# Splitting the score copies of a vision transformer's attention into five, and moving the weight transposes behind a value product

**Profiler page.** The page is one execution under the profiler, slowest core; times in us unless marked ns, Lnnn a source line. Parts: engine busy times, 40 slices in busy tenths (PEclk is TensorE's granted clock), DMA queues, the critical chain, the costliest instruction groups (busy, mean ns, idle before and its releaser), DMA issues. The chain is left out here.

```text
span 756.7 us, 14650 instructions
## 1 busy us (share of the span) xinstructions
PE 722.8 (96%) x5106; PEld 624.0 (82%) x5107; DVE 524.3 (69%) x1094; ACT 387.9 (51%) x752; POOL 122.4 (16%) x162
## 2 busy tenths in 40 slices
PE   7999999999999999999999998999899888999994
PEld 5887897979798897979798886687788788898883
DVE  3377988989898888989898899797822222222664
ACT  1556557474646557474646555522155444453463
POOL 2000000000000000000000000100046566664131
PEclk9999999999999999999999999999999999999998
DMA  9951010010101010010000016100022222220811
GB/s 279 301 172 36 1 53 20 25 47 24 47 24 47 0 44 27 24 35 24 12 24 13 1 48 199 47 11 1 1 66 71 69 70 75 66 67 33 271 65 51
DMA packets 27532, 47.11 MB, mean 62 GB/s; under 512 B 3626, under 2 KB 18768, under 8 KB 27500
## 3 DMA queue, kind: packets, MB, share of 16 engines
q1 hardware_dynamic: 23072, 36.91, 15.3%
q0 software_dynamic: 4224, 9.71, 4.0%
q10 hardware_dynamic: 204, 0.07, 0.1%
HBM read 35.40 MB, written 13.12 MB: 64 GB/s over the span
## 5 line engine op out<-in xcount | busy, mean ns | idle before, releaser
L1260 PE MATMUL ps_S<-attnT,v_sb 128*128 128x128 f32 x704 | 88.2, 279 | 10.8 <-ACT attnT L1567 10.7
L1260 PEld LDWEIGHTS ps_S<-attnT,v_sb 128*128 128x128 f32 x704 | 83.2, 194 | 13.4 <-ACT attnT L1567 13.1
L701 POOL TENSOR_TENSOR rs<-ve,neg_half 111x2 f32<-111x2 f32 x11 | 12.2, 1110 | 457.9 <-DVE ve L1808 457.9
L2143 DVE COPY attnT<-ps_S 128x256 f32<-128x256 f32 x44 | 18.6, 424 | 97.2 <-PE ps_S L1274 52.6
L1716 DVE COPY_PREDICATED table<-bit,table 111x112 f32<-111x112 int16 (+6 forms) x110 | 75.1, 683 | 11.2
L872 PE MATMUL ps_X<-wkv_sb,hT 128*111 128x512 f32 (+1 forms) x176 | 80.5, 598 | 0.0
L916 PE MATMUL ps_X<-oT,wout_sb 128*128 128x222 f32 x320 | 61.9, 351 | 0.0
L916 PEld LDWEIGHTS ps_X<-oT,wout_sb 128*128 128x128 f32 x320 | 60.1, 190 | 0.2 <-issue 0.2
L797 PE MATMUL ps_S<-hT,wq_sb 128*128 128x222 f32 (+1 forms) x320 | 60.0, 345 | 0.0
L872 PEld LDWEIGHTS ps_X<-wkv_sb,hT 128*111 128x111 f32 (+1 forms) x176 | 28.5, 173 | 35.5 <-issue 34.5
L797 PEld LDWEIGHTS ps_S<-hT,wq_sb 128*128 128x128 f32 x320 | 57.6, 189 | 0.1
(11 more groups left out here) (301 smaller groups left out, 1386.3 us busy)
## 6 DMA issues: line engine op xcount, KB each, us to landing
down_sb<-in_x_dram SPq DMA_DIRECT2D x10, 648.0 KB
gu_sb<-y_d SPq DMA_DIRECT2D x8, 512.0 KB, 6.6
h_d<-hT SPq DMA_DIRECT2D x11, 222.0 KB, 2.5
kept<-h_d SPq DMA_DIRECT2D x11, 222.0 KB, 2.6
h_d<-h SPq DMA_DIRECT2D x10, 222.0 KB
wkv_sb<-in_L_attn_Wkv_dram SPq DMA_DIRECT2D x2, 1024.0 KB, 12.4
gu_sb<-in_L_ffn_gate_w_dram SPq DMA_DIRECT2D x2, 1024.0 KB, 10.9
gu_sb<-in_L_ffn_up_w_dram SPq DMA_DIRECT2D x2, 1024.0 KB, 11.7
```

Source lines behind the costliest of these rows:

```text
L1260: mm = nc.tensor.matmul(S[:, i, j * FF + f * P:j * FF + f * P + P], held[:, i, k, j, f * P:f * P + P], xgT[:, i, k], start=(k == 0), stop= ...
```

**Timings so far.**

| what | value |
|---|---|
| time, median of 3 runs | 758.44 us (758.2 to 758.81) |
| time of the profiled execution | 758.44 us |
| its span in the trace | 756.7 us |
| TensorE matmuls busy | 722.8 us (96%) |
| TensorE weight loads busy | 624.0 us (82%) |
| VectorE busy | 524.3 us (69%) |
| ScalarE busy | 387.9 us (51%) |
| GpSimd busy | 122.4 us (16%) |

**Task.**

```python
# per image and head, N = 37 tokens, d = 64
sim = jnp.einsum('bid,bjd->bij', q, k) * scale
G = sigmoid(sim)                       # gates
P = reverse_cumsum(G)                  # distances
E = jnp.einsum('bnc,ct->bnt', q, pos_emb)   # table, looked up at P
attn = softmax(sim + interpolate(E, P))
out = jnp.einsum('bij,bjd->bid', attn, v)
```

**Change tried.** The three overlapping score copies become five. Three go first, with no wait between them: image 1 for rows 32 to 63, image 2 for rows 64 to 110, image 0 for rows 0 to 31. Two small ones follow when the first two are done: image 0 for rows 32 to 36 and image 1 for rows 64 to 73. Each copy still covers all 16 heads. In group 0 of every pair but the first, ScalarE puts the first value copy between the three and the two; in the first pair and in group 1 the five stand together. TensorE now multiplies `values(p, 1, 0)` before it transposes the weights, in all pairs, where only the last pair did so before.

```diff
@@ TensorE, pair(p, ahead, ahead2)
                 for s in range(2):
                     values(p, 0, s)
-                if ahead:
-                    turn_weights(p * 2 - 1, True)
-                    values(p, 1, 0)
-                else:
-                    values(p, 1, 0)
-                    turn_weights(p * 2 - 1, True)
+                values(p, 1, 0)
+                turn_weights(p * 2 - 1, True)
+                if not ahead:
                     turn(0)
                 values(p, 1, 1)
@@ ScalarE
-            def score(p, a):
+            def own(g, a, b, p0, p1, signal):
+                nc.scalar.copy(own_place(a, p0, p1), own_scores(b, p0, p1)).then_inc(signal, 1)
+
+            def score(p, a, step):
...
-                nc.scalar.copy(own_place(a, 0, ROWS), own_scores(2, 0, ROWS)).then_inc(sim_part, 1)
-                act.wait_ge(sim_part, g * 2 + 1)
-                nc.scalar.copy(own_place(a, 0, 2 * TOK), own_scores(1, 0, 2 * TOK)).then_inc(sim_part, 1)
-                act.wait_ge(sim_part, g * 2 + 2)
-                nc.scalar.copy(own_place(a, 0, TOK), own_scores(0, 0, TOK)).then_inc(sim_sb, 2)
+                if step == 0:
...
+                    own(g, a, 1, 32, 64, sim_part)
+                    own(g, a, 2, 64, ROWS, sim_part)
+                    own(g, a, 0, 0, 32, sim_part)
+                elif rows_of(g) == ROWS:
+                    act.wait_ge(sim_part, g * 3 + 2)
+                    own(g, a, 0, 32, TOK, sim_sb)
+                    own(g, a, 1, 64, 2 * TOK, sim_sb)
@@ ScalarE, pair(p, ahead, ahead2)
-                score(p, 0)
+                score(p, 0, 0)
                 values(p, 0, 0)
+                score(p, 0, 1)
                 if not ahead:
                     softmax_exp(p * 2 - 1)
                 gates(p, 0)
...
-                score(p, 1)
+                for step in range(2):
+                    score(p, 1, step)
```

More of the change, by code:

```diff
@@ L1326, in keys @@
                                k_banks[s][:, :2 * COLS].rearrange("p (f a r) -> p f a r", f=2, a=2)).then_inc(k_sb, 1)
-            def score(p, a):
+            def own(g, a, b, p0, p1, signal):
+                nc.scalar.copy(own_place(a, p0, p1), own_scores(b, p0, p1)).then_inc(signal, 1)
+            def score(p, a, step):
                 g = p * 2 + a
[L1331 to L1339, removed]
-                nc.scalar.copy(own_place(a, 0, ROWS), own_scores(2, 0, ROWS)).then_inc(sim_part, 1)
-                act.wait_ge(sim_part, g * 2 + 1)
-                nc.scalar.copy(own_place(a, 0, 2 * TOK), own_scores(1, 0, 2 * TOK)).then_inc(sim_part, 1)
-                act.wait_ge(sim_part, g * 2 + 2)
-                nc.scalar.copy(own_place(a, 0, TOK), own_scores(0, 0, TOK)).then_inc(sim_sb, 2)
+                if step == 0:
+                    act.wait_ge(sim_done, g + 1)
+                    if a == 0 and not first(p) and not last(p):
+                        act.wait_ge(table_sb, g + 1)
+                    if not first(p):
+                        act.wait_ge(logits, g - 1)
+                    if rows_of(g) < ROWS:
+                        nc.scalar.copy(own_place(a, 0, PACKED)[:, :BH], own_scores(0, 0, PACKED)[:, :BH]
+                                       ).then_inc(sim_sb, 2)
+                        return
+                    own(g, a, 1, 32, 64, sim_part)
[5 more added lines that the diff above has]
+                    own(g, a, 1, 64, 2 * TOK, sim_sb)
             def tables_out(p, a):
@@ L1437, in first_pair @@
                     nc.scalar.copy(qT[:, 2 * s:2 * s + 2, :ROWS], of_group(QA_BANKS[s])).then_inc(qa_sb, 1)
-                score(0, 0)
+                for step in range(2):
+                    score(0, 0, step)
                 gates(0, 0)
@@ L1452, in first_pair @@
                 values(0, 1, 1)
-                score(0, 1)
+                for step in range(2):
+                    score(0, 1, step)
                 tables_out(0, 1)
```

**Predicted.** The prediction took TensorE to set the time in the attention pairs. It summed 758.4 us, 0.9 for the first pair and 0.7 for nine middle pairs to 760.0 us, with a range of 757.6 to 761.5 us.

**Effect.** Run time went up by 1.0%.

The changed kernel takes 766.0 us in the median of four runs (765.3 to 767.17), beside 758.51 us (758.2 to 758.81) for the kernel before. The ratio is 1.010, with a 95% interval of 1.0087 to 1.0112. Eleven further runs of the changed kernel took 765.17 to 766.81 us.

What follows compares the result with a forecast made beforehand.

Steps and rivals of the forecast that it cites:

- That only TensorE's waits for ScalarE's copies count: Attention pairs: TensorE, busy all 40 us of a middle window, sets the time; the change counts only where it waits.
- One wait exchanged for another at the first value copy: Middle pair: TensorE's value product waits for the first value copy, which ends 0.15 us later than the transposes' old wait.
- 0 to 0.15 us lost per pair: Middle pairs: net loss on TensorE after exchanging the waits, about 0.7 us over nine pairs.
- the gain of "about 0.1": Middle pairs: TensorE may get about 0.1 us back by transposing without a wait.
- The first pair: First pair: five copies 0.61 us apart end at 30.22, so VectorE's table copy and TensorE come 0.9 us later.
- VectorE's slack: Attention pairs: gates and VectorE delayed about 1.2 us per pair, taken up as VectorE is busy 35 of 40 us.
- The other side: Nine pairs: value copy ready in time, each wins some 0.3 us; time 756.6 us; faster by over 0.2% given 0.13.
- The direction forecast as likeliest: Whole kernel: slower by over 0.2%, given a chance of 0.48, against 0.39 for within 0.2%.

**Why the prediction was wrong.**

The main cause: the two extra score copies cost ScalarE 0.73 us each, although they move 5 and 10 rows, and they push back what stands behind them, until TensorE has to wait for it. Of the 6.8 us lost up to the last group's scores they make about 4.5. The first pair, where VectorE's table copy and behind it TensorE wait for the last score copy, pays 1.38 us. The nine middle pairs pay some 0.24 each, 2.2 in all, because the second value copy, for which TensorE's value product waits, stands behind them: with that copy moved ahead of the gates these pairs fell from 13.20 us to 12.96 between the scores of their two groups. The last pair pays 0.89.

The other 2.3 us is the new order. The value product now waits for the first value copy, and a middle pair that took 12.72 us before keeps 0.24 of its loss in this wait. With TensorE's new order and the three old copies a middle pair took 13.05 us and the whole kernel 761.37 us, against 759.59 for the kernel before on the same chip. By itself the new order so costs 0.33 us a pair rather than 0.24, as three copies that wait for one another let the first value copy end 0.09 us later than three that don't.

**That only TensorE's waits for ScalarE's copies count** held for ten of the eleven pairs. The granted clock was 1.00 in the middle windows, and all of the loss lies in the stretch between a pair's two scores. In the last pair TensorE waits for VectorE.

**One wait exchanged for another at the first value copy** was right in kind, and near in size by luck. The prediction had the product's weight load 6.01 us after the scores begin; it came 6.09 us after them. Two errors nearly cancelled: the copies ahead of it were 0.23 us slower than counted, and the load followed the end of the value copy after 0.05 us where 0.21 had been taken over from the transposes.

**"0 to 0.15 us lost per pair" was the step that failed.** The prediction weighed the old wait against the new one at the first value copy and got about 0.7 us over the nine middle pairs. Measured were 0.48 us a pair and 4.5 in all. Two things were missing.

The second value copy was not in the sum. It ended 7.93 us after the scores before, 0.9 us ahead of the weight load that needs it. Behind two further copies it ended at 9.57, and TensorE waited; this is the 0.24 us that came back when it was moved.

And the gain of "about 0.1" from transposing without a wait didn't come. The transposes still wait for the last score copy, which is now the fifth: their first load follows its end after 0.21 us, before and after. In the changed kernel this hides behind the matmuls of the value product. With the first value copy moved forward, so that the product followed at once, the transposes were held up by the fifth copy and the product's second half by the second value copy, and the pair still took 13.21 us. Nor was there much to win: in the kernel before, the transposes began 5.87 us after the scores, and the earliest that TensorE can go on, seen in the run with the first value copy forward, is 5.75. The first transpose was also followed by the next after 0.18 us rather than 0.10, so the wait that the change set out to remove was worth some 0.2 us a pair, an estimate from these starts.

**The first pair** was right as a mechanism and too small: 0.9 us predicted, 1.38 measured. The prediction put five copies 0.61 us apart, a distance read between a score copy and a value copy. Score copies follow each other at 0.73 us, even without a wait between them; with their waits they had stood 0.75 and 0.80 us apart (242.42, 243.17 and 243.97 in a middle pair). So the waits that the change took away were worth about 0.1 us in three copies, and each copy that it added cost seven times that.

**VectorE's slack** did take up the later gates in the middle pairs, as predicted, though they came 1.5 us later and not 1.2: its wait for TensorE's scores shrank from 1.67 to 0.66 us, and the longer pair gave it the other 0.5. In the last pair there was none, which the sum left out. TensorE waits there for VectorE's weights, its transposes began 9.57 us after the scores rather than 8.67, and with gates later still (the second value copy ahead of them) 10.24. In the kernel before it already waited for them, 0.95 us; in the changed one 1.29.

**The other side**, that the value copy is ready when TensorE wants it and each middle pair wins some 0.3 us, didn't come. Where the first value copy was made ready, by moving it forward, the pair won nothing. The direction forecast as likeliest, slower, was right, and the time was 4.5 us above the range.

The medians are 7.5 us apart and the pairs account for 6.8. The clock explains part of the rest: the runs with a mean granted clock of 0.995 took 758.5 and 758.73 us before and 765.3 and 765.41 after, 6.7 us apart, and of the five slowest runs of the changed kernel none had more than 0.991. Why some runs have a lower granted clock stays open.

By the Trainium skill ("ScalarE: Activation LUTs", What ACT_TABLE_LOAD costs) an ACTIVATE with immediate scale and bias takes 186 ns and 0.833 ns more for each element of a lane, measured there on tiles of 128 rows. An estimate from it for 666 elements is 741 ns, beside 705 ns in the median of the 105 score copies here, of 5 to 47 rows, so the trace is 5% lower and shows that fewer rows save nearly nothing.

**What to carry to other kernels.**

Splitting a copy by partitions adds whole copies: on ScalarE one of 5 rows cost 0.70 us and one of 111 rows 0.72, so taking away two cheap semaphore waits (0.1 us together) doesn't pay for two more instructions (1.46 us). Before removing a wait, ask how much earlier TensorE could go on without it; here it was some 0.2 us. When instructions are added to an engine that has slack, list everything behind them in its row and when another engine needs each; the copy that had 0.9 us to spare was the one that came to set the pair. And read the distance between instructions from the same kind of neighbours, since a gap between two different ones can hide an overlap that the others don't have.

**What the runs showed of the hardware.**

Score copies of 5, 10, 32 and 47 rows all take 702 to 710 ns, and those of 111, 74 and 37 rows took 707 to 724. The view of one line, of the kernel after:

```profile
L1326 ACT COPY simS<-ps_S x105: 702/705/710, 27.1 to 458.7; 32x666 f32<-32x666 f32 x42, 47x666 f32<-47x666 f32 x21, 5x666 f32<-5x666 f32 x21, 10x666 f32<-10x666 f32 x21
```

Whether two ScalarE instructions overlap went with the partitions at which they start. The timeline of the run with the first value copy early:

```profile
246.14 0.71 ACT L1326 COPY simS<-ps_S 32x666 f32<-32x666 f32 x1 [1.00 <-DVE table L1793]
246.87 0.71 ACT L1326 COPY simS<-ps_S 47x666 f32<-47x666 f32 x1
...
247.60 0.59 ACT L1379 COPY v_sb<-ps_X 111x512 f32<-111x512 f32 x1
...
248.09 0.70 ACT L1326 COPY simS<-ps_S 32x666 f32<-32x666 f32 x1
248.81 0.71 ACT L1326 COPY simS<-ps_S 5x666 f32<-5x666 f32 x1
```

The copies start at partitions 32, 64, 0, 0 and 32. Where the start changes, the next begins 0.02 us after the end of the one before (246.87, 247.60, 248.81); where it stays at 0, the next begins 0.10 us ahead of it (248.09, with the value copy ending at 248.19). In the changed kernel the value copy follows a score copy at partition 0, and is 0.61 us behind it; here it follows one at partition 64, and is 0.73 behind. The Trainium skill ("ScalarE: Activation LUTs", What ACT_TABLE_LOAD costs) has back-to-back ACTIVATEs overlap by about 93 ns; the trace, of copies here, shows that for neighbours that start at the same partition, and not for the others. No run was made for this alone, so that the start is what decides is an inference from these neighbours.
